# Eight probability buffers and three summing transfer chains in a four-layer attention and convolution kernel

### What is the reference?

```python
# layer 0 (first attention); b = 8, hc = 32, n = 4096
q = conv1x1(xq, fq_weight(wq), bq).reshape(b, hc, n).transpose(0, 2, 1)
k = conv1x1(xq, fq_weight(wk), bk).reshape(b, hc, n)
v = conv1x1(xq, fq_weight(wv), bv).reshape(b, hc, n).transpose(0, 2, 1)
z = jax.nn.softmax(jnp.einsum('bqc,bck->bqk', q, k), axis=-1)
z = jnp.einsum('bqk,bkc->bqc', z, v)
# layer 1 (second attention): a softmax of exp(-dist_sq / (2 sigma^2)), so two exponentials
similarity = jnp.exp(-dist_sq / (2.0 * sigma * sigma))
attention = jax.nn.softmax(similarity, axis=-1)
attention_out = jnp.einsum('bnm,bcm->bnc', attention, v)
# layer 3 (third attention); f, g have 8 channels, h has 64
scores = jnp.einsum('bkn,bkm->bnm', f, g)
beta = jax.nn.softmax(scores, axis=1)
o = jnp.einsum('bcn,bnm->bcm', h, beta)
out = gamma[0] * o + xf
```

### What does the change do?

There are eight buffers of probabilities for six, in all three attentions. The space comes from `xin`, which now lies in the first half of `tab`; the sum of the third chain lies in the second half of `tab`. So the clearing of `tab` moves from the start of GpSimd's program into the second attention (slot 24 of it). In the first attention, blocks 0, 1 and 2 have 15 chunks each on three chains (before: 8 on two) and leave 5, 7 and 7 to TensorE (before: 7, 13 and 13). In the third attention, blocks 0, 1 and 2 have 14 chunks on three chains (before: 10 on two) and leave 4 to TensorE (before: 7). Block 3 of each keeps its division, as does the second attention. GpSimd's own additions go from 16, 10, 10 to 11, 9, 9 in the first attention's first three blocks, and from 14 to 13 in each of the third's.

```diff
--- before.py
+++ after.py
@@ -50,7 +50,7 @@
 MAXES = QCHUNKS * KGROUPS
 WIDE_MAXES = QCHUNKS * BLOCKS
 WIDE_PAIRS = 2 * QCHUNKS
-PBUF = 6
+PBUF = 8
 
 PAD_ROWS, PAD_COLS, LEFT = H + 2, W + 4, 2
 MAGIC = 12582912.0
@@ -74,20 +74,20 @@
     return [c for c in range(CHUNKS) if taken(c)]
 
 
-TENSOR_CHUNKS = {0: [[6, 12, 17, 28, 29, 30, 31]] + [[4, 5, 10, 11, 12, 17, 21, 24, 27, 28, 29, 30, 31]] * (BLOCKS - 2)
+TENSOR_CHUNKS = {0: [[12, 28, 29, 30, 31]] + [[4, 7, 12, 28, 29, 30, 31]] * (BLOCKS - 2)
                  + [chunks_where(lambda c: c % 2 or c > CHUNKS - 4)],
                  1: [chunks_where(lambda c: c >= 10 and c % 3 == 2 or c >= CHUNKS - 2)]
                  + [chunks_where(lambda c: c >= 10 and c % 3 == 1 or c >= CHUNKS - 2)] * (BLOCKS - 1),
-                 3: [[9, 14, 19, 24, 29, 30, 31]] * (BLOCKS - 1) + [[11, 18, 27, 29, 30, 31]]}
+                 3: [[13, 29, 30, 31]] * (BLOCKS - 1) + [[11, 18, 27, 29, 30, 31]]}
 
 VECTOR_CHUNKS = {0: [[]] * (BLOCKS - 1) + [[4, 6, 12, 14, 18, 22]],
                  1: [list(range(6))] + [[]] * (BLOCKS - 2) + [[4, 6, 11, 17, 23]],
                  3: [[]] * (BLOCKS - 1) + [[5, 7, 13, 17, 21, 25]]}
 
-CHAINS = 2
-QUEUE_CHUNKS = {0: [[[4, 10, 16, 22], [7, 13, 19, 25]]] + [[[3, 9, 16, 22], [6, 13, 19, 25]]] * (BLOCKS - 2) + [[[], []]],
-                1: [[[], []]] * BLOCKS,
-                3: [[[5, 10, 15, 20, 25], [7, 12, 17, 22, 27]]] * (BLOCKS - 1) + [[[9, 14, 19, 24], []]]}
+CHAINS = 3
+QUEUE_CHUNKS = {0: [[[3, 8, 13, 18, 23], [5, 10, 15, 20, 25], [6, 11, 16, 21, 26]]] * (BLOCKS - 1) + [[[], [], []]],
+                1: [[[], [], []]] * BLOCKS,
+                3: [[[6, 11, 16, 21, 26], [7, 12, 17, 22, 27], [9, 14, 19, 24]]] * (BLOCKS - 1) + [[[9, 14, 19, 24], [], []]]}
 POOL_CHUNKS = {L: [[c for c in range(CHUNKS)
                     if c not in VECTOR_CHUNKS[L][j] and c not in TENSOR_CHUNKS[L][j] and c not in sum(QUEUE_CHUNKS[L][j], [])]
                    for j in range(BLOCKS)] for L in LAYERS}
@@ -333,7 +333,7 @@
 
 
 
-FILLER_STEP, ONES_STEP, KEYS_STEP, LAST_STEP = 2, 3, 9, 18
+FILLER_STEP, ONES_STEP, KEYS_STEP, LAST_STEP = 2, 3, 9, 17
 
 
 class Chain:
@@ -385,7 +385,6 @@
         conv_abs = sb("conv_abs", [P, 9 * C])
         conv_w = [sb(f"conv_w{i}", [P, 6, C], BF16) for i in range(2)]
 
-        xin = sb("xin", [P, XCOLS])
         xq = sb("xq", [P, XCOLS])
         x1 = sb("x1", [P, XCOLS])
         x2 = sb("x2", [P, XCOLS])
@@ -395,6 +394,9 @@
         conv_given = x2[:, 0:2 * 6 * C].rearrange("p (i n) -> p i n", i=2)
         conv_whole = x2[:, 2 * 6 * C:2 * 15 * C].rearrange("p (i n) -> p i n", i=2)
         tab = sb("tab", [P, 2 * XCOLS])
+
+        xin = tab[:, 0:XCOLS]
+        chain_sum = tab[:, XCOLS:XCOLS + BLOCK]
         t1 = sb("t1", [P, HALF])
         t2 = sb("t2", [P, HALF])
         zt = sb("zt", [P, HALF])
@@ -490,6 +492,7 @@
         conv_w_ready = sem("conv_w_ready")
         vector_step = sem("vector_step")
         pool_step = sem("pool_step")
+        tab_cleared = sem("tab_cleared")
         sizes_ready = sem("sizes_ready")
 
         x_ready = sems("x_ready")
@@ -596,6 +599,10 @@
 
             return 2 - 2 * (g % 2) + t if L == 1 else (2 * g + t) % 3
 
+        def chain_total(chain):
+
+            return sum_v[chain][:, :] if chain < len(sum_v) else chain_sum
+
         def sums_read(L, j):
 
             return (den_ready[L], j + 1) if L else (pv_done[0], (j + 1) * CHUNKS)
@@ -655,7 +662,6 @@
             starts += [(own_parts[1][:, :, 2:4], KEY_SCALE), (key_parts[:, :, 0:2], KEY_SCALE)]
             starts += [(padded[i][:, rows, :], 0.0) for i in range(2) for rows in (slice(0, 1), slice(H, PAD_ROWS))]
             starts += [(padded[i][:, :, cols], 0.0) for i in range(2) for cols in (slice(0, LEFT), slice(LEFT + W, PAD_COLS))]
-            starts.append((tab[:, :], 0.0))
             step = Chain(pool, pool_step)
             ts, tt = pool.tensor_scalar, pool.tensor_tensor
 
@@ -740,7 +746,7 @@
 
                         pool.wait_ge(*sums_read(*block_before(L, j)))
                     pool.wait_ge(*probs_done(L, g))
-                    total = sum_v[chain][:, :]
+                    total = chain_total(chain)
                     if n == 0:
                         pool.dma_start(total, probs_of(L, g)).then_inc(queue_sum[L][chain], 16)
                     else:
@@ -768,6 +774,10 @@
             for n in range(KEYS_STEP, LAST_STEP):
                 start_with(n)
             for slot in range(SLOTS):
+                if slot == START[1] + 24:
+
+                    pool.wait_ge(*sums_read(0, BLOCKS - 1))
+                    pool.memset(tab[:, :], 0.0).then_inc(tab_cleared, 1)
                 if slot == MIDDLE_WORK + 1:
 
                     pool.wait_ge(divided[1], BLOCKS)
@@ -1161,7 +1171,7 @@
                     for chain, chunks in enumerate(QUEUE_CHUNKS[0][j]):
                         if chunks:
                             pe.wait_ge(queue_sum[0][chain], queue_sums(0, j + 1, chain))
-                            work.append((ones[:, 0:D], sum_v[chain], width))
+                            work.append((ones[:, 0:D], chain_total(chain), width))
                 for n, (left, right, col) in enumerate(work):
                     for a in range(4):
                         mm = pe.matmul(ps_o[D * a:D * (a + 1), col:col + width], left, right[:, a * width:(a + 1) * width],
@@ -1218,7 +1228,7 @@
                 for chain, chunks in enumerate(QUEUE_CHUNKS[L][j]):
                     if chunks:
                         pe.wait_ge(queue_sum[L][chain], queue_sums(L, j + 1, chain))
-                        add_up(sum_v[chain], not begun, False)
+                        add_up(chain_total(chain), not begun, False)
                         begun = True
                 pe.wait_ge(pool_sum[L], pool_sums(L, j + 1))
                 mm = add_up(sum_p[j % 2], not begun, closing)
@@ -1645,7 +1655,7 @@
 
                     if j == 0:
 
-                        dve.wait_ge(pool_ready, LAST_STEP)
+                        dve.wait_ge(tab_cleared, 1)
                     for t in range(2):
                         to = tab[half(t), :].rearrange("p (h j s k) -> p h j s k", h=H, j=BLOCKS, s=2)[:, :, j, t, :]
                         ins = tt(to, unnorm[half(t), :].rearrange("p (k h) -> p h k", h=H),
```

### What did one profiled run look like?

The page is one execution under the profiler, slowest core; times in us unless marked ns, Lnnn a source line. Parts: engine busy times, 40 slices in busy tenths (PEclk is TensorE's granted clock), DMA queues, the critical chain, the costliest instruction groups (busy, mean ns, idle before and its releaser), DMA issues.

```text
span 783.0 us, 16271 instructions; the slowest of 8 cores (779.3 to 783.0 us)
## 1 busy us (share of the span) xinstructions
PE 736.2 (94%) x6544; PEld 250.2 (32%) x6544; DVE 484.1 (62%) x768; ACT 596.0 (76%) x860; POOL 545.6 (70%) x355
## 2 busy tenths in 40 slices
PE   6899989999999989999999999977999999999997
PEld 2344444564544322221221221432422222222222
DVE  6889978888533651199110132497889888797242
ACT  2767766776888979999999999465766667677674
POOL 7609969668586568699899776500078598697784
PEclk9999999999999999999999999999989999999999
DMA  5013524515400000000000000000017437267041
GB/s 151 1 32 92 102 55 98 114 56 98 88 2 23 1 21 0 1 1 2 1 0 1 1 0 1 2 1 0 1 55 135 81 106 150 42 162 135 2 108 40
DMA packets 14235, 38.41 MB, mean 49 GB/s; under 512 B 2448, under 2 KB 4816, under 8 KB 14160
## 3 DMA queue, kind: packets, MB, share of 16 engines
q0 software_dynamic: 8784, 31.20, 18.7%
q1 hardware_dynamic: 5376, 6.18, 2.8%
HBM read 2.96 MB, written 1.05 MB: 5 GB/s over the span
## 4 chain that ended last, share of the span: by engine, by line
PE 74%; DVE 10%; issue 6%; ACT 5%; DMA 3%; POOL 2%; SPq 0%; ACTq 0%; DVEq 0%; POOLq 0%
PE ps_o L1192 30%; PE ps_s L1138 9%; PE ps_o L1167 9%; PE ps_s L1105 7%; PE ps_d L1205 5%; PE ps_m L1299 3%; PE ps_m L1105 2%; DMA sum_v<-probs 2%; DVE sim L1368 2%; POOL sum_p L727 2%; ACT sim L948 2%; PE ps_s L1299 1%; DVE maxes L1373 1%; ACT sim L898 1%; PE ps_d L1027 1%
## 5 line engine op out<-in xcount | busy, mean ns | idle before, releaser
L727 POOL TENSOR_TENSOR sum_p<-sum_p,probs 128x1024 f32<-128x1024 f32 x166 | 399.4, 2406 | 47.9 <-ACT probs L928 24.7
L953 ACT ACTIVATE probs<-ps_s 128x512 f32<-128x512 f32 x512 | 275.5, 597 | 112.4 <-PE ps_s L1138 63.9
L1192 PE MATMUL ps_o<-probs,values 128*64 128x512 f32 x1024 | 278.7, 624 | 3.4 <-ACT unnorm L805 1.9
L1373 DVE TENSOR_REDUCE maxes<-ps_m 128x1 f32<-128x512 f32 x252 | 166.9, 684 | 26.7 <-PE ps_m L1105 14.1
L948 ACT ACTIVATE sim<-ps_s 128x1024 f32<-128x1024 f32 x128 | 128.9, 1082 | 7.1 <-PE ps_s L1138 6.9
L928 ACT ACTIVATE probs<-sim 128x2048 f32<-128x2048 f32 x63 | 124.3, 1973 | 0.0
L727 POOL TENSOR_TENSOR sum_p<-probs 128x1024 f32<-128x1024 f32 x12 | 28.4, 2363 | 117.0 <-ACT probs L953 103.8
L1373 DVE TENSOR_REDUCE maxes<-ps_s 128x1 f32<-128x512 f32 x132 | 90.5, 686 | 13.2 <-PE ps_m L1299 8.4
L1105 PE MATMUL ps_s<-q,k 128*32 128x512 f16 x1024 | 82.8, 380 | 4.8 <-ACT probs L953 4.5
L1138 PE MATMUL ps_s<-q,k 128*128 128x512 f16 x256 | 77.4, 385 | 4.9 <-ACT sim L948 4.8
L1192 PEld LDWEIGHTS ps_o<-probs,values 128*64 128x64 f32 x1024 | 51.4, 136 | 89.6 <-issue 63.5
(11 more groups left out here) (255 smaller groups left out, 829.1 us busy)
## 6 DMA issues: line engine op xcount, KB each, us to landing
sum_v<-probs POOLq DMA_DIRECT2D x58, 512.0 KB, 4.6
xin<-in_x SPq DMA_DIRECT2D x4, 256.0 KB, 6.8
out<-x SPq DMA_DIRECT2D x4, 256.0 KB, 2.9
x<-zt POOLq DMA_DIRECT2D x3, 256.0 KB, 3.5
x<-in_convn SPq DMA_DIRECT2D x1, 576.0 KB, 9.9
q<-high SPq DMA_DIRECT2D x16, 32.0 KB, 1.9
k<-high SPq DMA_DIRECT2D x16, 32.0 KB, 3.1
q<-low SPq DMA_DIRECT2D x14, 32.0 KB, 1.9
```

What stands on the lines that cost most here:

```text
L727: tt(total[:, :], other, probs_of(L, g), ALU.add).then_inc(pool_sum[L], 1)
L953: act.activation(probs_of(L, g)[:, bank(t)], landing(score_bank(L, g, t)), ACT.Exp)\
L1192: mm = pe.matmul(ps_o[half(t), :], values[L][:, c, :], probs_of(L, g)[:, bank(t)], start=(c == 0), stop=(c == CHUNKS - 1))
L1373: dve.tensor_reduce(maxes[:, at:at + 1], landing(max_bank(L, i)), AX.X, ALU.max).then_inc(max_taken[L], 1)
```

### How long did it take before?

| what | value |
|---|---|
| time, median of 3 runs | 788.37 us (788.03 to 788.43) |
| the profiled execution: its own time, span of its slowest core | 784.8 us, 783.0 us |
| TensorE busy (matmul) | 736.2 us, 94% of the span |
| ScalarE, GpSimd, VectorE busy | 596.0, 545.6, 484.1 us |
| chain that ended last | PE 74%, DVE 10%, issue 6%, ACT 5%, DMA 3%, POOL 2% |
| GpSimd additions `sum_p<-sum_p,probs` (L727) | x166, mean 2406 ns |
| transfers `sum_v<-probs` | x58, 512 KB each, median 4.6 us from issue to landing |
| clearing of `tab` by GpSimd (L664) | 3512 ns, at 29.7 us |
| TensorE's granted clock, mean over the span | 0.991 |

### What was predicted before the run?

TensorE was taken to bound the stretches changed. Fewer products with ones save about 7.5 us, buffers and fewer additions 1, less 1 to 1.5 for waits on VectorE's maxima: about -7 us, so 781.5 us, range 777.5 to 788.

### What happened to the run time?

Change in run time: +0.72%.

The changed kernel takes 793.12 us (median of 4 runs, 792.64 to 793.5), against 788.26 us before. The ratio, which is estimated over the runs and not the quotient of the two medians, is 1.0072, with a 95% interval of 1.0052 to 1.0092, so it is slower by about 0.7%. In the profiled execution the slowest core (core 6) spans 791.7 us; core 1, on which the page of before was taken, spans 789.7 us for 783.0.

What follows compares the result with a forecast made beforehand.

Steps and rivals of the forecast that it cites:

- 17 products with ones (operands): First and third attention: TensorE drops 11 and 6 products with ones, net of 3 added in each.
- What TensorE's work is worth: First and third attention: 11 fewer operands at 0.43 us and 6 at 0.45 save about 7.5 us.
- The buffers: First attention, block 0, TensorE idle about 3 us: two more buffers and fewer GpSimd additions may give back 1 us.
- transfers that back up: First and third attention: chains back up, 2 us lost in each of six blocks, about 793 us; less likely, slower 0.11.
- that sum for the third attention only: Ten transfers a block at near 3 us each; 14 between chunks 6 and 27, about 36 us, come to 42 us.
- GpSimd's issues: 33 further issues at 0.88 us, about 6 us more a block in the first attention, held by GpSimd's slack.
- VectorE's maxima: Maxima must fit into blocks some 2 us shorter; waits on them take off 1 to 1.5 us of the gain.
- The clearing of tab: Moved into the second attention, its 3.5 us fall off the path.

### Why was the prediction wrong?

The prediction said 781.5 us from 788.4, because TensorE bounds the first and third attention and loses 17 products with ones (operands) there; the measured time is 793.1 us, outside its range and on the other side.

- **Main cause.** With 15 chunks a block summed by transfers in the first attention, the transfers need more time of the DMA engines than the part of the block in which they can be out has, and the work behind them falls late. A 512 KB transfer takes all 16 DMA engines for about 2.5 us (29.1% of 791.7 us, for 91 of them and three smaller ones), so 15 need 37.5 us of a block that had 54. They can't use all of it: the chunks lie between numbers 3 and 26 of 32, and the trace shows the issues held up early in the block by GpSimd's quantisation and then bunched. On core 1 the DMA share was 1.06 to 1.07 from 134 to 158 us of block 1, and TensorE's idle time falls into that stretch and just behind it. The median landing went from 4.6 to 7.9 us, ScalarE waited 9.7 us in two blocks for buffers that transfers still read, and TensorE was idle for 10.9 of 115.2 us there (104.3 busy), where it had been idle for 1.0 of 107.6. With the accumulating transfers cut to half their columns and the same issues the kernel took 777.65 us; with 12 transfers a block for 15 in the first attention it took 780.2; with the first attention's division put back it took 781.8. The first attention's part therefore costs 11.3 us, where the prediction had it gain 4.7. The clock is not the cause: on core 1, at a mean granted clock of 0.991 in both, the changed kernel spans 789.7 us and the one with the division put back 777.2.
- **What TensorE's work is worth.** The prediction priced an operand at 0.43 to 0.48 us and counted 11 fewer in the first attention and 6 in the third. That was right wherever the transfers kept up. The third attention's new division, added to the eight buffers alone, gained 2.5 us (784.2 to 781.8), forecast 2.7. Block 1 of the first attention took 52.3 us with the accumulating transfers halved, 2.2 us less than before, as five operands should.
- **The buffers.** The prediction gave two more buffers and fewer additions 1 us. With both divisions of chunks put back and only the buffers, `xin`'s place and the clearing changed, the kernel gained about 4 us (788.3 to 784.2): 2.4 us of it in block 0 of the first attention on core 1, where ScalarE's waits for transfers fell from 5.9 to 0.9 us. That term was too small, but in the changed kernel, with its 15 transfers, the same block took 50.8 us, as before the change.
- **The step that failed.** The prediction did weigh transfers that back up, with GpSimd waiting in order and ScalarE short of free buffers, priced that case at 793 us, and held it less likely because a transfer landed after 4.6 us and a chain had 8 us between its links. The 4.6 us was the landing with at most two chains and a DMA share of 0.4 to 0.5; in that trace an accumulating transfer with no other of the chains' beside it already took 4.5 to 4.6 us. With three in flight each also waits for the others: 4.6 us and one or two further services of 2.5 us is an estimate of 7 to 9.6 us, and the trace after has 7.9. A landing time read at a low load was used as if it were a constant. The DMA share in the trace before was there to be multiplied instead: eight transfers gave 0.40 in a block of the first attention, fifteen would give 0.75, before any bunching. The prediction did that sum for the third attention only, where it turned out harmless, and at near 3 us a transfer, having taken ten in a stretch that moved the bytes of nearly twelve (113 GB/s over 55 us); at 2.5 us its 14 transfers need 35 us, not 42, of 36. That its price for this case, 793 us, is the measured time is luck: it lost 2 us in each of six blocks of both attentions, and the loss lay almost wholly in three blocks of the first.
- **GpSimd's issues and VectorE's maxima.** The prediction let GpSimd's slack hold the further issues, and this was right: with the accumulating transfers halved GpSimd was as busy as in the changed kernel (85.4 and 84.7 us in two blocks) and the kernel was 15 us faster. It took off 1 to 1.5 us for waits on VectorE's maxima. With 12 transfers a block TensorE waited for them for 0.4 us in blocks 1 and 2 of the first attention, but in the changed kernel it waited for them once for 1.3 to 1.7 us in the third attention's block 1, for 0.8 us with the first attention's division put back, and its clock fell behind that wait on seven of eight cores (below).
- **The clearing of tab.** Its 3.5 us of GpSimd in the second attention cost nothing that can be seen: the kernel that differs only in it, `xin`'s place and the buffers is faster.

That one chain's round trip is not the main limit is shown by the same 15 chunks on five chains: 796.05 us, no waits of GpSimd for a chain in blocks 1 and 2, landings of up to 11.9 us, and 146 GB/s as with three chains. The Trainium skill, "DMA: Bandwidth & Descriptors", under "Issuing engines are not separate DMA queues", says that transfers run on the same 16 DMA engines and interleave, whichever engine started them. The chains here are all issued by GpSimd, and that five of them moved no more bytes per second than three agrees with it.

Two things stay open. The third attention bears 14 transfers a block and still gains, though with the first attention's division put back the DMA share was 1.04 at 200 GB/s over 30 us. That it has no quantisation on GpSimd inside its blocks, and asks for its sums later after a block's end, could explain it, but neither was tried. The other is the clock. In the changed kernel the third attention's block 1 took 55.7 us on core 6, and the same division with the first attention's put back took 51.6 us. The stretch in question, core 6, changed kernel and then the one with the first attention's division put back:

```profile
640.00:670.00 30.00, 29.92 (x183) 7.24 (x181) 28.54 (x44) 22.02 (x41) 24.95 (x20) 1.00 0.84 190
670.00:693.00 23.00, 20.65 (x127) 4.67 (x127) 16.43 (x25) 12.49 (x23) 15.15 (x9) 0.85 0.51 97
```

```profile
640.00:670.00 30.00, 29.15 (x191) 6.84 (x189) 26.26 (x43) 21.00 (x39) 22.95 (x17) 1.00 1.04 200
670.00:693.00 23.00, 22.37 (x160) 5.95 (x155) 19.48 (x30) 15.48 (x29) 20.79 (x13) 1.00 0.29 91
```

The granted clock was 0.85 there, which is 1.2 GHz for about 7 of the 23 us and 2.4 GHz for the rest. That costs about 3.4 us on this core, and half as much on most others. The trace shows what came just before: the clock was 1.00 up to 676 us, TensorE then had just idled for 1.7 us in one piece, waiting for VectorE's maxima, and from 676 to 677.5 us the clock was 0.60, then 0.50. On core 1, in the same block of the changed kernel:

```profile
PE ps_m L1045 <- DVE maxes L1383: 1.4, 1, 1.4
```

On core 5, where this wait was the shortest, 1.3 us, the clock stayed at 1.00, and so it did on all cores with the first attention's division put back, where the wait was 0.8 us. So the fall follows the longer wait; that the wait set it off, and why it was longer in the same code, is not shown. The clock belongs to the measured loss, but it is a small part: on core 1 the whole block lost 2.2 of 12.5 us.

### What carries over to other kernels?

Before more work is moved to transfers, multiply: the DMA share of the stretch, times the new number over the old, over the part of the block in which the transfers can really be out. Here a share of 0.59, the mean of two blocks, cost nothing, and one of 0.69 in the same blocks cost 3.8 us a block, against eight transfers, while the third attention had 0.64 to 0.74 with hardly any such waits; so it is the part of the block in which the share stays near 1 that has to be looked at. There the landing time of the old trace no longer holds, and the waits come back through the buffers that the transfers read. Change the number of buffers, the number of chains and the number of chunks one at a time: here the buffers were worth about 4 us, the third attention's chunks 2.5 us, twelve chunks in the first attention some 1.6 us more (780.2 for 781.8, in intervals that overlap), and three too many took back 12.9.

### What did the runs show of the hardware?

- Accumulating transfers from SBUF to SBUF of 512 KB ran at about 200 GB/s in these traces when the DMA share was 1.04, over 30 us: 2.5 to 2.6 us each of all 16 engines. The Trainium skill, "DMA: Bandwidth & Descriptors", under "Anatomy of one DMA — SWDGE (gpsimd) path", fits a transfer with 2.0 us and its bytes at 436 GB/s. By that a 512 KB one would be an estimated 3.2 us, with 1.2 us of it moving data; the plain copies that begin a chain, with nothing beside them, landed after 2.9 to 3.1 us, which agrees with the total. The accumulating ones took 4.5 to 4.6 us with nothing beside them, and together the transfers moved at less than half of that rate, and the measurement decides.
- The cost of more transfers set in abruptly: in the same two blocks 12 transfers left TensorE idle for 1.0 of 105.9 us, and 15 for 10.9 of 115.2 us.
- Halving the columns of the accumulating transfers, with the number of issues and of packets unchanged, lowered the median landing into `sum_v` in those blocks from 7.9 to 4.1 us.
